# Mean as columns, and first keys centred in two pieces, in the prologue of an attention and feed-forward kernel

**Profiler page.** The page is one execution under the profiler, slowest core; times in us unless marked ns, Lnnn a source line. Parts: engine busy times, 40 slices in busy tenths (PEclk is TensorE's granted clock), DMA queues, the critical chain, the costliest instruction groups (busy, mean ns, idle before and its releaser), DMA issues.

```text
span 2369.5 us, 53906 instructions; the slowest of 8 cores (2357.4 to 2369.5 us)
## 1 busy us (share of the span) xinstructions
PE 2140.9 (90%) x19104; PEld 624.1 (26%) x19104; DVE 1419.9 (60%) x1903; ACT 2102.7 (89%) x2257; POOL 239.9 (10%) x266
## 2 busy tenths in 40 slices
PE   3678999998789999999999999999899999998496
PEld 0122233332222222222222222222222222222133
DVE  6757888887686665333586665222777663223683
ACT  3479999999989999999989999999899999998371
POOL 3410111111100000000000000000000000000200
PEclk8789999999999999999999999999999999999698
DMA  9946555656623221333333332333233323322134
GB/s 284 315 153 196 180 183 182 183 183 219 192 90 101 92 87 67 126 125 125 114 128 108 112 108 97 107 109 107 95 119 112 112 99 121 112 69 67 40 111 133
DMA packets 62129, 311.81 MB, mean 132 GB/s; under 512 B 8112, under 2 KB 12208, under 8 KB 47536
## 3 DMA queue, kind: packets, MB, share of 16 engines
q1 hardware_dynamic: 53424, 281.10, 37.3%
q0 software_dynamic: 8448, 27.27, 2.9%
HBM read 249.61 MB, written 58.72 MB: 130 GB/s over the span
## 4 chain that ended last, share of the span: by engine, by line
PE 48%; ACT 26%; DVE 11%; issue 7%; DMA 6%; ACTq 1%; POOL 0%; DVEq 0%; SPq 0%; POOLq 0%
ACT e L586 25%; PE aux L737 16%; PE sc L662 14%; PE nd L696 12%; PE sm L705 5%; DMA w1t<-w1q 2%; DMA xb<-x_tok 2%; DVE st L341 1%; DVE den L395 1%; DVE tc L328 1%; DVE tz L505 1%; DVE ta L424 1%; DVE tb L322 1%; DVE xq L329 1%; ACT vall L566 1%
## 5 line engine op out<-in xcount | busy, mean ns | idle before, releaser
L586 ACT ACTIVATE e<-sc 128x1024 bf16<-128x1024 f32 x2048 | 1970.3, 1021 | 77.5 <-PE sc L662 59.2
L662 PE MATMUL sc<-kb 64*128 64x512 bf16 x4096 | 804.0, 388 | 69.1 <-ACT e L586 51.3
L696 PE MATMUL nd<-e,vb 128*32 128x512 bf16 x6400 | 496.4, 387 | 1.0 <-ACT e L586 1.0
L662 PEld LDWEIGHTS sc<-kb 64*128 64x128 bf16 x4096 | 205.2, 92 | 867.9 <-issue 867.6
L705 PE MATMUL sm<-e,ones 128*32 128x512 bf16 x4096 | 401.8, 382 | 0.0
L737 PE MATMUL aux<-xq,w1t 128*128 128x512 bf16 x1024 | 299.1, 392 | 55.2 <-DVE xq L506 22.9
L737 PE MATMUL aux<-hq,w2t 128*128 128x512 bf16 x1024 | 285.5, 383 | 2.6 <-DVE hq L506 1.4
L379 DVE COPY num<-nd 128x512 f32<-128x512 f32 x32 | 22.1, 692 | 270.2 <-PE sm L705 270.2
L452 DVE TENSOR_SCALAR ta<-aux,b2q 128x512 f32<-128x512 f32 x24 | 18.0, 749 | 236.8 <-PE aux L737 236.1
L696 PEld LDWEIGHTS nd<-e,vb 128*32 128x32 bf16 x6400 | 97.0, 94 | 184.1 <-issue 184.1
L705 PEld LDWEIGHTS sm<-e,ones 128*32 128x32 bf16 x4096 | 111.3, 97 | 118.1 <-issue 11.2
(11 more groups left out here) (87 smaller groups left out, 1381.9 us busy)
## 6 DMA issues: line engine op xcount, KB each, us to landing
vb<-Vd SPq DMA_DIRECT2D x25, 2048.0 KB, 13.6
kb<-Kd SPq DMA_DIRECT2D x24, 2048.0 KB, 10.2
xb<-x_tok SPq DMA_DIRECT2D x16, 2048.0 KB, 11.4
wl<-w_piece SPq DMA_DIRECT2D x64, 512.0 KB, 4.0
w1t<-w1q SPq DMA_DIRECT2D x128, 256.0 KB, 2.6
w2t<-w2q SPq DMA_DIRECT2D x32, 1024.0 KB, 5.1
Kd<-kb SPq DMA_DIRECT2D x8, 2048.0 KB, 9.4
Vd<-vall SPq DMA_DIRECT2D x7, 2048.0 KB, 14.9
```

The lines of the kernel that those rows point to most:

```text
L586: a.activation(t["e"][k % NE], t["sc"][k % 2], AF.Exp, bias=t["shift"], scale=1.0).then_inc(S["exp"], 1)
L662: ins = te.matmul(t["sc"][k % 2][:, h * SW:(h + 1) * SW], kb[rows, kt * 128:(kt + 1) * 128], kb[rows, s * SW:(s + 1) * SW], start=True, st ...
L696: te.matmul(t["nd"][c:c + 32, :], vb[:, kt * 128 + c:kt * 128 + c + 32], e[:, h * SW:(h + 1) * SW], start=(kt == 0), stop=(kt == NKT - 1), ...
```

**Starting point.**

| what | value |
|---|---|
| median of 3 runs | 2372.51 us (2372.12 to 2612.28) |
| profiled execution, time | 2371.02 us |
| profiled execution, span of the slowest core | 2369.5 us |
| spans of the 8 cores | 2357.4 to 2369.5 us |
| busy share of the span: TensorE, ScalarE, VectorE, GpSimd | 90%, 89%, 60%, 10% |
| ScalarE exponentials, 2048 instructions | 1970.3 us busy, 1021 ns each |
| last load of the input has landed | 113.95 us |
| first exponential of the attention starts | 141.06 us |

**Reference program.**

```python
xn = layernorm(x)                                # per token
xh = xn.reshape(B, T, H, hd)                     # H = 16, hd = 64
xc = xh - mean(xh, axis=1)                       # mean over the 8192 tokens
corr = softmax(einsum('bthd,bThd->bhtT', xc, xc))
x = x + einsum('bhtT,bThd->bthd', corr, xh)
x = x + ffn(layernorm(x))                        # quantised, relu, dropout mask
```

**Patch.** For every tile and every pair of heads the tile's 128 features are now the stationary operand, and a single column of ones is the moving one, so that the sum over the tokens lands as a column of 128 features in PSUM. All eight columns are accumulated over all 64 tiles. The row, its scaling and the sixteen instructions that turned it are gone; the scaling by 1/T is in the copy to SBUF. Within a group the tiles are taken in the order 2, 0, 3, 1. The keys of the first pair are centred in two pieces, the first 1024 columns and the other 7168; the first scores wait for the first piece, those of the fifth double step and the store of the keys for the second.

```diff
 def store_k(p):
         if p == 0:
-            sp.wait_ge(S["kcent"], 1)
+            sp.wait_ge(S["kcent"], 2)
...
     v.wait_ge(S["tp"], NG)
-    v.tensor_scalar(t["murow"], t["meanps"], 1.0 / T, None, ALU.mult).then_inc(S["murow"], 1)
-    v.wait_ge(S["mups"], 1)
-    done(own(v.tensor_copy(t["mu"], t["mups"])))
+    done(own(v.tensor_scalar(t["mu"], t["mups"], 1.0 / T, None, ALU.mult)))
     v.wait_ge(S["kt_ev"], NG)
-    v.tensor_scalar(t["kb"][0], t["kb"][0], t["mu"][:, 0:1], None, ALU.subtract).then_inc(S["kcent"], 1)
+    for part in (slice(0, 1024), slice(1024, T)):
+        v.tensor_scalar(t["kb"][0][:, part], t["kb"][0][:, part], t["mu"][:, 0:1], None, ALU.subtract
+                        ).then_inc(S["kcent"], 1)
...
-        for j in range(4):
+        for j in (2, 0, 3, 1):
             kt = g * 4 + j
             te.wait_ge(S["norm_a" if j < 2 else "norm_p"], 2 * g + j % 2 + 1)
             te.transpose(t["tp"][g % 2][:, j * 128:(j + 1) * 128], t["vkt"][:, 0, kt, :], t["ident"])
-            for h in range(2):
-                ins = te.matmul(t["meanps"][:, h * 512:(h + 1) * 512], t["ones64"][:, 0:1],
-                                t["vkt"][:, 4 * h:4 * h + 4, kt, :], start=(kt == 0), stop=(kt == NKT - 1))
+            for p in range(NP):
+                ins = te.matmul(t["mups"][:, p:p + 1], t["vkt"][:, p, kt, :], t["ones64"][:, 0:1],
+                                start=(g == 0 and j == 2 and p == 0),
+                                stop=(g == NG - 1 and j == 1 and p == NP - 1))
         ins.then_inc(S["tp"], 1)
-    te.wait_ge(S["murow"], 1)
-    for p in range(NP):
-        ins = te.matmul(t["mups"][:, p:p + 1], t["murow"][0:1, p * 128:(p + 1) * 128],
-                        t["onesf"][0:1, 0:1], start=True, stop=True)
-    ins.then_inc(S["mups"], 1)
...
-            if i == 0 and n == 0:
-                te.wait_ge(S["kcent"], 1)
+            if n == 0 and i in (0, 4):
+                te.wait_ge(S["kcent"], 1 + i // 4)
...
-            t["murow"] = sb("murow", [1, D], F32, own)
...
-            t["meanps"] = ps("meanps", [1, D], F32, own)
             t["mups"] = ps("mups", [128, NP], F32, own)
```

More of the change, by code:

```diff
@@ L820, in build_program @@
         with contextlib.ExitStack() as own:
-            t["murow"] = sb("murow", [1, D], F32, own)
-        with contextlib.ExitStack() as own:
             t["wo"] = two("wo", [128, 1024], BF16, stack=own)
@@ L880, in build_program @@
         names = ["init", "l_c", "dve", "act", "stat", "rstd", "norm_a", "norm_p", "nmr", "tp", "kt_ev", "ktp", "kev", "s_v7",
-                 "murow", "mups", "kcent", "qk", "exp", "av", "ev_nd", "ev_sm", "resid", "acc", "psq", "lnsum", "auxev", "rstd2", "xq", "hq", "ffn",
+                 "kcent", "qk", "exp", "av", "ev_nd", "ev_sm", "resid", "acc", "psq", "lnsum", "auxev", "rstd2", "xq", "hq", "ffn",
                  "wq", "masked", "yout",
```

**Outcome.** Run time went down by 0.53%.

The changed kernel takes 2362.28 us, the median of 6 runs (lowest 2359.64), beside 2373.03 us for the kernel before (six runs too, lowest 2371.80). The ratio is 0.9947, with a 95% interval of 0.9935 to 0.996: 9.5 to 15.4 us less, 12.6 us in the middle. Some runs of both kernels were disturbed (up to 2555.33 and 2612.28 us); the ratio leaves them out, the medians do not. The profiled execution took 2359.81 us, its slowest core spanned 2358.3 us.

A forecast was written before the change was run, and what follows sets the result against it. ScalarE was taken to bound the attention, its first exponential waiting for a serial prologue chain. Savings of 5.3 us on the chain and about 1.1 on the tiles, about 6.5 together, gave 2372.5 − 6.5 = 2366 us, range 2360 to 2371.

The forecast's parts named there:

- The chain behind the mean: End of the prologue, last mean matmul to first exponential: about 2 us instead of 7.3, a gain of 5.3 us.
- The store of the last values: Before the first exponential, which also waits for it: claimed not to bind, as its weight load went out at 133.40 us.
- The matmuls of the mean: TensorE in the prologue: about the same cost, 1.2 us per tile; with the new order four tiles end 1.1 us earlier.
- The way to a slower kernel: Prologue: 0.25 us per one-column matmul, 9 us per group against 7.1, about 2397 us; chance of over 2% slower 0.02.
- What of the prologue reaches the end: Whole kernel: ScalarE bounds the attention, so about 6.5 us saved in the prologue should reach the end.
- The clock fear: TensorE after the lighter prologue matmuls: its clock may stay low for longer and lose part of the gain; no size given.

**Why the forecast held, and which of its terms were off.**

The forecast was a gain of 6.5 us, to 2366 us, within 2360 to 2371. Measured were 2362.28 us and a ratio of 0.9947 (0.9935 to 0.996), about 12.6 us less. Direction and mechanism were right; the size was about half, and the range held with little to spare, since two of the six runs (2359.64 and 2359.81 us) lie below it.

**The main cause.** ScalarE starts the attention earlier after the last input group: from VectorE's last negated mean, which ends the statistics of that group, to the first exponential the eight cores took 15.66 us before and 7.70 us after, 7.96 us less. When eleven idle copies on VectorE held that start back to 15.81 us, with everything else as in the changed kernel, the ratio to the kernel before was 0.9999 (0.9989 to 1.0009). So nothing of the gain is left when the attention starts as late as before.

**The chain behind the mean: right, for another reason short.** The forecast was 7.3 us down to about 2, by dropping the scaling of the row, its turning and seven eighths of the first centring. From the scaling of the mean to the first exponential the cores took 7.80 us before (7.30 in the core that the forecast read). The remaining chain is 2.01 us long, as measured with the old row matmuls added back, where nothing else held the exponential. In the changed kernel it was 3.08 us, so that 4.72 us went in place of the 5.3 forecast.

**The store of the last values, forecast not to bind: wrong.** Now that the rest is faster it binds in all eight cores: the first exponential also waits for the store of the last 128 KB of values, and the difference of 3.08 and 2.01, 1.07 us, is its price as a mean (0.4 to 0.6 us in five cores, 1.2 to 2.6 in three). The weight load that goes out when the store has landed was issued at 133.40 us in the kernel before, and the forecast start was 134.5, which seemed to leave room. The store did not move: that weight load goes out 6.56 us after GpSimd's last normalisation begins before the change and 6.41 us after it, as means of the cores, while the chain would have let the first exponential start 5.4 us after that normalisation begins (3.40 and 2.01), 2.5 us sooner than the 7.9 forecast. This wait swallowed what the smaller parts were worth: with the keys centred in one piece the first exponential came only 0.8 us later, not 2.05, and with the old order of tiles not later at all (7.45 us against 7.70, one execution each).

**The matmuls of the mean, forecast to cost about the same: the term that was mis-sized.** The forecast gave each one-column matmul the 0.12 us of the instructions that had turned the row, eight of them and a transpose 1.2 us per tile, and so put 1.1 us on the end of the prologue, "more if the matmuls are cheaper". Measured, a tile takes 0.32 us. The instructions that turned the row work on float32 with one partition; the new ones are bfloat16 with 128. The eight span 0.40 us and one alone lasts 0.165, so they start every (0.40 − 0.165) / 7 = 0.034 us on average. The instructions that turned the row took 0.12 us each where the granted clock was 1.00 and 0.22 where it was 0.50 (1.91 and 3.54 us for sixteen).

The Trainium skill, in "TensorE: Matmul & The Clock Gate", section "Weight-path perf modes", says that a full stationary tile of 128 columns loads about twice as fast when its type is not float32. The trace agrees in direction, with 0.034 us here and 0.12 to 0.22 us for the float32 ones; but those differ in more than the type, so no run here shows that the type is the cause. The page's formula for a load in its section "LDWEIGHTS", 128 / 1.2 = 107 ns, halved gives an estimate of 53 ns, and the measurement is below it.

With light tiles TensorE keeps up with the normalisation, and ScalarE no longer waits for the transposes of the group before. From the start of GpSimd's last normalisations to the scaling of the mean the cores took 6.65 us before and 3.40 after: 3.25 us in place of 1.1. This is shown by the run in which the old row matmuls were added back to the changed kernel and used for nothing: 7.15 us, the first exponential 2.67 us later, and a ratio of 0.9969 (0.9957 to 0.998). With the new order and the two pieces alone, and the mean still a row, the stretch to the first exponential was 13.30 us: 2.36 of the 7.96 us. The other 5.6 came with the columns.

**The way to a slower kernel** did not come: the forecast feared 0.25 us for each one-column matmul, and 9 us for a group of four tiles against 7.1 us between the arrivals of two groups. The eight matmuls of a tile span 0.40 us. The 7.1 us was itself read a little low: 113.95 us is the landing of the fifteenth load of that core, the sixteenth landed at 118.88, which makes 7.4 us per group.

**What of the prologue reaches the end: more than forecast, and not settled.** The forecast let every microsecond of the prologue count once. The prologue accounts for 8.0 us, the times for 9.5 to 15.4, and in the run with the start held back 8.1 us of delay cost as much, a ratio of 0.9999 in place of 0.9947. That the time is that of the slowest core does not explain it: over the executions that the ratios count, the mean span of the eight cores was 2353.8 us in the changed kernel (four executions) and 2365.3 with the start held back (nine), 11.5 us for 8.1. In the profiled executions the stretch from the first to the last exponential, as a mean of the cores, was 2040.2 us before, 2038.6 after, 2042.9 with the start held back, but also 2043.7 with the old order of tiles, where the start was early.

Much of that difference lies in one place, in the middle of the second pair of heads. With the start held back, core 1 shows there:

```profile
229.97 1.23 DVE L322 SCALAR_TENSOR_TENSOR ta<-wl 128x1024 f32<-128x1024 f32 x1 [6.84 <-DMA wl<-w_piece]
...
234.57 0.75 DVE L366 TENSOR_SCALAR kb<-ktp,mu 128x1024 bf16<-128x1024 bf16 x1
...
235.47 0.37 PE L676 MATMUL ktp<-ident,vall 128*128 128x128 bf16 x2 [4.42 <-DVE kb L366]
...
236.53 1.02 ACT L588 ACTIVATE e<-sc 128x1024 bf16<-128x1024 f32 x1 [4.31 <-PE sc L660]
```

and core 1 of the changed kernel at the same place:

```profile
222.01 10.45 ACT L586 ACTIVATE e<-sc 128x1024 bf16<-128x1024 f32 x11 [0.76 <-PE sc L658]
```

With the start held back VectorE waits for a load of weights and centres the next keys late, TensorE waits for that, and ScalarE for the scores: 4.31 us idle, where core 1 of the changed kernel had 0.76. From the 65th to the 129th exponential, the second pair, the cores took 61.6 us in the changed kernel, 62.5 in the kernel before and 64.2 with the start held back, but 64.3 with the old order of tiles. In cores whose granted clock fell to 0.50 after that wait it was 62.2 to 65.9 us, in the others 59.6 to 62.0 (the first three of these kernels). In these single executions the wait does not follow the start alone, so what adds 1.5 to 7.4 us to the 8.0 is left open.

**The clock fear.** The forecast allowed that lighter matmuls in the prologue would keep TensorE's clock low for longer. It did stay low for longer in the changed kernel, at no cost. In the kernel before, the granted clock rose to 1.00 now and then in the prologue, yet it was back at 0.50 in all eight cores when the first scores began. In the changed kernel the first rise on record comes at 133.1 to 142.4 us, after the first scores of each core. In both, the scores of a key tile took 0.61 us (two matmuls) for the first five to seven key tiles of every core, and 0.39 us soon after.

**What to carry to other kernels.**

A chain that runs once, between a load-bound prologue and a compute-bound main part, was worth at least its full length here, whatever its share of the span; hold the start back by idle work to see whether it is the whole gain. When a small sum over the partitions is needed per feature, take the data as the stationary operand and one column of ones as the moving one: it lands where it is used, and for bfloat16 a tile cost 0.32 us here, transpose included, against 1.16 with the row, both at the lower level of the clock. Before adding the gains of several parts, look for the next wait on the same instruction: here a store, which cut a piece of 2.05 us to 0.8.

**Not expected of the hardware.**

Sixteen float32 instructions with a one-row stationary operand took 1.91 us in one core and 3.54 in another of the same execution of the kernel before. The granted clock was 1.00 there in the first and 0.50, the lower level of 1.2 GHz, in the second. Stretches of core 1 and core 3 (us, then busy us and instructions of TensorE, its loads, VectorE, ScalarE, GpSimd; granted clock; share and GB/s of the transfers):

```profile
134.00:137.00 3.00, 1.88 (x16) 1.86 (x16) 0.98 (x1) 0.35 (x1) 0.00 (x0) 1.00 0.88 279
...
132.00:136.00 4.00, 3.23 (x16) 3.26 (x16) 0.62 (x1) 0.00 (x0) 0.00 (x0) 0.50 0.76 259
```

A granted clock of 1.00 in such a row is not always one that was granted: where a trace holds no record of the clock, the row reads 1.00 as well. In the changed kernel it reads 1.00 in the whole prologue and at the start of the attention, yet the first record of core 6 is a rise to 1.00 at 137.6 us, and until then the two score matmuls of a key tile take 0.61 us, behind it 0.39, as in the kernel before, whose records show 0.50 for just these. One stretch and two pairs of score matmuls of that core:

```profile
134.00:137.00 3.00, 3.00 (x22) 0.72 (x20) 0.00 (x0) 2.02 (x4) 0.00 (x0) 1.00 0.75 224
```

```profile
134.15 0.61 PE L658 MATMUL sc<-kb 64*128 64x512 bf16 x2
...
140.93 0.39 PE L658 MATMUL sc<-kb 64*128 64x512 bf16 x2 [0.30 <-ACT e L586]
```

Before a clock is read off a row, compare the duration of matmuls of one shape. For the same reason the mean granted clock of two kernels is not to be compared: the cores of the changed kernel read 0.98, those of the kernel before 0.96 to 0.97, and the difference lies in the prologue, where the kernel before has 34 to 89 us per core recorded at 0.50 and the changed one no record.
